# Query-by-key masks moved from TensorE to a masked maximum on VectorE, and the turned causal mask to a selection on GpSimd

**Trace summary.** How to read it: one execution, slowest core, us unless ns; L and a number is a source line. 1 busy time by engine, 2 the same in 40 slices (tenths; PEclk the granted TensorE clock), 3 DMA queues, 4 the chain that set the end, 5 groups by cost and what they waited for, 6 DMA issues and landing times. The chain is left out here.

```text
span 1947.5 us, 44516 instructions
## 1 busy us (share of the span) xinstructions
PE 1595.1 (82%) x15468; PEld 1269.0 (65%) x15468; DVE 1160.1 (60%) x2717; ACT 908.4 (47%) x2675; POOL 753.3 (39%) x1108
## 2 busy tenths in 40 slices
PE   1899998759999980095899999999999568874998
PEld 0576666636666650095788788888887456654998
DVE  5444543633444438965766766767776457666677
ACT  1455544624444430152466656556656546653332
POOL 3633320053233206423555555555555465523000
PEclk9999999869999995598999999999999779995999
DMA  4322220043323205300000000000000045420000
GB/s 108 101 84 84 75 76 12 6 117 86 101 82 98 86 3 179 108 1 1 1 1 2 0 0 0 0 0 0 0 0 1 25 132 141 133 71 1 12 16 16
DMA packets 80636, 95.52 MB, mean 49 GB/s; under 512 B 12030, under 2 KB 71646, under 8 KB 75112
## 3 DMA queue, kind: packets, MB, share of 16 engines
q1 hardware_dynamic: 79048, 88.58, 16.0%
q10 hardware_dynamic: 1440, 4.98, 0.7%
HBM read 71.07 MB, written 21.00 MB: 47 GB/s over the span
## 5 line engine op out<-in xcount | busy, mean ns | idle before, releaser
L641 DVE TENSOR_REDUCE cross_negmax<-cross_scoreA 128x4 f32<-128x512 f32 x256 | 175.9, 689 | 240.9 <-PE cross_scoreA L703 238.9
L1202 POOL TENSOR_TENSOR rot_kz<-rot_cosp,rot_sinp 64x256 f32<-64x256 f32 x256 | 195.7, 764 | 256.4 <-DVE rot_sinp L1295 246.8
L538 ACT ACTIVATE cross_expT<-cross_scoreB 128x512 f32<-128x512 f32 x256 | 151.8, 598 | 177.7 <-PE cross_scoreB L703 177.1
L1243 ACT ACTIVATE rot_probs<-rot_score,rot_negmax 128x128 f32<-128x128 f32 x512 | 181.3, 368 | 52.0 <-DVE rot_negmax L1303 51.6
L641 DVE TENSOR_REDUCE self_negmax<-self_scoreA 128x4 f32<-128x512 f32 x128 | 87.3, 684 | 140.4 <-PE self_scoreA L703 140.4
L1235 ACT COPY rot_pT<-rot_turn 128x512 f32<-128x512 f32 x128 | 75.2, 588 | 184.2 <-PE rot_turn L1380 182.7
L1212 POOL TENSOR_TENSOR rot_probs<-rot_probs,rot_inv 128x512 f32<-128x512 f32 x128 | 133.2, 1041 | 28.5 <-DVE rot_inv L1318 17.6
L1295 DVE SCALAR_TENSOR_TENSOR rot_cosp<-rot_q,v_L_attn_bq,v_rope_cos 128x256 f32<-128x256 f32 x128 | 61.8, 483 | 134.5 <-PE rot_k L898 130.8
L1371 PE MATMUL rot_score<-rot_kz,rot_qT 128*128 128x256 f32 x512 | 132.3, 381 | 0.0
L703 PE MATMUL cross_scoreA<-cross_ks,cross_qs 125*128 125x128 bf16 x1024 | 104.1, 226 | 21.7 <-DMA cross_ks<-mask_scratch 20.5
L703 PEld LDWEIGHTS cross_scoreA<-cross_ks,cross_qs 125*128 125x128 bf16 x1024 | 66.6, 101 | 67.6 <-issue 47.5
(11 more groups left out here) (313 smaller groups left out, 4677.6 us busy)
## 6 DMA issues: line engine op xcount, KB each, us to landing
stack_scratch<-cross_part SPq DMA_DIRECT2D x32, 384.0 KB, 5.0
cross_qs<-stack_scratch SPq DMA_DIRECT2D x64, 192.0 KB
cross_ks<-stack_scratch SPq DMA_DIRECT2D x64, 192.0 KB
stack_scratch<-self_part SPq DMA_DIRECT2D x16, 384.0 KB, 4.6
self_qs<-stack_scratch SPq DMA_DIRECT2D x32, 192.0 KB
self_ks<-stack_scratch SPq DMA_DIRECT2D x32, 192.0 KB
bf_w_up<-in_L_ffn_up_weights SPq DMA_DIRECT2D x9, 512.0 KB, 4.0
bf_w_down<-in_L_ffn_down_weights ACTq DMA_DIRECT2D x9, 512.0 KB, 4.2
```

The source lines that it names most:

```text
L538: act.activation(expT[:, j % 4, :], scoreB[j % 2][:], ACT.Exp).then_inc(exp_done, 1)
L641: dve.tensor_reduce(to, scoreA[u % 2][:].rearrange("p (h k) -> p h k", h=G), AX.X, ALU.max, negate=True).then_inc(max_done, 1)
L1202: pool.tensor_tensor(kz[r, q, k, :, i, :], cosp[r, k % 2, 1, :].rearrange("p (b t) -> p b t", b=2), sinp[r, k % 2, 1, :].rearrange("p (b t ...
L1243: act.activation(probs[:, k % 4, i * S:(i + 1) * S], scoreb[k % 2][:, i * S:(i + 1) * S], ACT.Exp, bias=negmax[:, k % 4, i:i + 1], accum_o ...
```

**Starting point.**

- time, median of 3: 1953.67 us (1953.66 to 1955.98)
- the profiled execution: 1949.28 us, span 1947.5 us
- TensorE matmul busy: 1595.1 us (82%)
- VectorE busy: 1160.1 us (60%)
- ScalarE busy: 908.4 us (47%)
- GpSimd busy: 753.3 us (39%)
- first score of "self" to last: 53.4 to 317.3 us
- first mask product of "cross0" to last: 411.7 to 706.6 us

**Computes.**

```python
# layer 0, self attention (causal); V has 32 columns per head
Q = _split_heads(x, H)
K = _split_heads(x @ Wk + bk, H)
V = _split_heads(x @ Wv + bv, H)
mask = jnp.where(causal, 0.0, -jnp.inf).astype(x.dtype)
scores = jnp.einsum('bhqd,bhkd->bhqk', Q, K) + mask
attn = jax.nn.softmax(scores, axis=-1)
o = jnp.einsum('bhqk,bhkd->bhqd', attn, V)
...
# layer 0, cross attention; bias is an input of 32 x 1 x 128 x 128, here all zeros
q = q * HEAD_DIM ** (-0.5)
logits = jnp.einsum('btnh,bfnh->bnft', k, q) + bias
weights = jax.nn.softmax(logits, axis=-1)
attn = jnp.einsum('bnft,btnh->bfnh', weights, v)
```

**Modification.** In "self" and "cross0", pass A no longer has a mask product. Instead VectorE adds the mask as it takes the maximum: one instruction per head reads the scores from PSUM and the mask from SBUF, writes the negated sum to a bfloat16 tile that nothing reads, and its minimum to one column. In pass B of "self" the causal product goes as well: GpSimd sets the exponentials of hidden keys to zero, in place, and TensorE weighs after that. Pass B of "cross0" keeps its two products. The query-by-key mask of "cross0" is loaded whole to a tile of its own, so the split into two halves on ScalarE and GpSimd handles half as many columns. GpSimd's work is spread over the 8 units of a step, with the selection first in each. The turned causal tile is dropped.

```diff
+        seen = None if kind == "cross1" else sb("seen", [P, 3, G, S], BF16)
...
-            mraw = sb("mraw", [P, 2, 2, W2])
-            mask = sb("mask", [P, LANES, 2, 2, 2, S], F32R)
+            mask_q = sb("mask_q", [P, LANES, 2, S])
+            mraw = sb("mraw", [P, 2, 2, S])
+            mask = sb("mask", [P, LANES, 2, 2, S], F32R)
...
+        MAXES = 8 if kind == "cross1" else 8 * G
...
-                    for i, name in enumerate(("mask_q", "mask_k")):
-                        sp.dma_start(mraw[:, n % 2, i, :].rearrange("p (b k) -> p b k", b=2),
-                                     a[name][:, 2 * n:2 * n + 2, :]).then_inc(mask_loaded[n % 2], 16)
+                    sp.dma_start(mraw[:, n % 2], a["mask_k"][:, 2 * n:2 * n + 2, :]).then_inc(mask_loaded[n % 2], 16)
+                    if has(n - LANES):
+                        sp.wait_ge(max_done, MAXES * (n - LANES + 1))
+                    sp.dma_start(mask_q[:, n % LANES], a["mask_q"][:, 2 * n:2 * n + 2, :]).then_inc(
...
-                pool.wait_ge(max_done, 4 * i + 4)
+                pool.wait_ge(max_done, MAXES // 2 * (i + 1))
...
+            def keep_past(n, j):
+
+                pool.wait_ge(exp_done, 8 * n + j + 1)
+                seen = expT[:, j % 4, :].rearrange("p (h q) -> p h q", h=G)
+                pool.affine_select(out=seen, in_=seen, compare_op=ALU.is_ge, fill=0.0, base=0,
+                                   pattern=[[0, G], [1, S]], channel_multiplier=-1).then_inc(kept, 1)
...
+                for u in range(8):
+                    e, j = second(t, u)
+                    if own and has(e):
+                        keep_past(e, j)
+                    if u == 0 and has(t - 4):
+                        split_max(t - 4, 1)
+                    if u == 2 and kind != "cross0" and has(t):
...
+                    if u == 4 and has(t - 3):
+                        split_max(t - 3, 0)
+                    if u == 5 and has(t):
+                        part_of = lambda k: part[:, t % 2, :, k, :]
...
+                    if u == 6 and has(t):
...
+                    n = t - 2
+                    if u == 7 and masked and has(n):
+                        pool.wait_ge(mask_high, n + 1)
+                        pool.tensor_tensor(mask[:, n % LANES, 1], mraw[:, n % 2], mask[:, n % LANES, 0].bitcast(F32),
+                                           ALU.subtract).then_inc(mask_split, 1)
...
                     if u == 5 and masked and has(n):
-                        act.wait_ge(mask_loaded[n % 2], 32 * (n // 2 + 1))
+                        act.wait_ge(mask_loaded[n % 2], 16 * (n // 2 + 1))
                         if has(n - LANES):
                             act.wait_ge(b_ready, 8 * (n - LANES + 1))
-                        act.copy(mask[:, n % LANES, 0].rearrange("p s b k -> p (s b k)"),
-                                 mraw[:, n % 2].rearrange("p s t -> p (s t)")).then_inc(mask_high, 1)
+                        act.copy(mask[:, n % LANES, 0], mraw[:, n % 2]).then_inc(mask_high, 1)
...
                         to = negmax[:, k % 2, b, G * g:G * g + G] if own else negmax[:, k % 2, b, head(g, 0):head(g, 3) + 1:2]
-                        dve.tensor_reduce(to, scoreA[u % 2][:].rearrange("p (h k) -> p h k", h=G),
-                                          AX.X, ALU.max, negate=True).then_inc(max_done, 1)
+                        if kind == "cross1":
+                            dve.tensor_reduce(to, scoreA[u % 2][:].rearrange("p (h k) -> p h k", h=G),
+                                              AX.X, ALU.max, negate=True).then_inc(max_done, 1)
+                        else:
+                            if masked and u == 0:
+                                dve.wait_ge(mask_q_loaded[k % LANES], 16 * (k // LANES + 1))
+                            hidden = v["causal"][:] if own else mask_q[:, k % LANES, b, :]
+                            for i in range(G):
+                                dve.tensor_tensor_reduce(seen[:, (8 * k + u) % 3, i, :], scoreA[u % 2][:, i * S:(i + 1) * S], hidden, -1.0, 3e38,
+                                                         ALU.add, ALU.min, to[:, i:i + 1]).then_inc(max_done, 1)
...
-            def mask_product(out, n, b, turned):
-                if own:
-                    m = v["causal_t" if turned else "causal"][:].unsqueeze(1).to_broadcast([P, G, S])
-                    pe.matmul(out[:].rearrange("p (h k) -> p h k", h=G), identb[:], m, start=True, stop=False)
-                elif masked:
-                    for k in range(2):
-                        m = mask[:, n % LANES, k, int(turned), b:b + 1, :].to_broadcast([P, G, S])
-                        pe.matmul(out[:].rearrange("p (h k) -> p h k", h=G), v["ident_r"][:], m, start=(k == 0), stop=False)
+            def mask_product(out, n, b):
+                for k in range(2):
+                    m = mask[:, n % LANES, k, b:b + 1, :].to_broadcast([P, G, S])
+                    pe.matmul(out[:].rearrange("p (h k) -> p h k", h=G), v["ident_r"][:], m, start=(k == 0), stop=False)
 
...
                     h = head(g, i)
                     mm = pe.matmul(out[:, i * S:(i + 1) * S], stationary[0:rows, n % LANES, h, b * S:(b + 1) * S],
                                    moving[0:rows, n % LANES, h, b * S:(b + 1) * S],
-                                   start=(kind == "cross1"), stop=(kind == "cross1" or i == G - 1))
+                                   start=alone, stop=(alone or i == G - 1))
                 mm.then_inc(ready, 1)
...
-                    if masked:
-                        pe.wait_ge(mask_split, n + 1)
                 if 8 * n + j >= 2:
-                    pe.wait_ge(max_done, 8 * n + j - 1)
-                mask_product(scoreA[j % 2], n, j // 4, False)
+                    pe.wait_ge(max_done, MAXES // 8 * (8 * n + j - 1))
                 scores(scoreA[j % 2], qs, ks, ROWS_A, n, j, a_ready)
 
             def score_b(n, j):
+                if j == 0 and masked:
+                    pe.wait_ge(mask_split, n + 1)
...
-                mask_product(scoreB[j % 2], n, j // 4, True)
+                if masked:
+                    mask_product(scoreB[j % 2], n, j // 4)
                 scores(scoreB[j % 2], ks, qs, ROWS_B, n, j, b_ready)
...
-                pe.wait_ge(exp_done, 8 * n + j + 1)
+                pe.wait_ge(kept if own else exp_done, 8 * n + j + 1)
```

More of the change, by code:

```diff
@@ L187, in _ @@
             pool.memset(v["causal"][:], 0.0).then_inc(masks_zero, 1)
-            pool.memset(v["causal_t"][:], 0.0).then_inc(masks_zero, 1)
-            pool.wait_ge(masks_zero, 2)
+            pool.wait_ge(masks_zero, 1)
             pool.affine_select(out=v["causal"][:], in_=v["causal"][:], compare_op=ALU.is_ge, fill=MASKED,
                                base=0, pattern=[[-1, S]], channel_multiplier=1).then_inc(masks_ready, 1)
-            pool.affine_select(out=v["causal_t"][:], in_=v["causal_t"][:], compare_op=ALU.is_ge, fill=MASKED,
-                               base=0, pattern=[[1, S]], channel_multiplier=-1).then_inc(masks_ready, 1)
             pool.memset(v["ones"][:], 1.0)
@@ L291, in narrow_attention @@
         ctx_loaded, mask_loaded = several("ctx_loaded", 4), several("mask_loaded", 2)
+        mask_q_loaded = several("mask_q_loaded", LANES)
         stacked = several("stacked", LANES)
@@ L299, in narrow_attention @@
         b_ready, exp_done, pv_done, o_copied = sem("b_ready"), sem("exp_done"), sem("pv_done"), sem("o_copied")
+        kept = sem("kept")
         recip_done, norm_done, spread_done = sem("recip_done"), sem("norm_done"), sem("spread_done")
@@ L405, in _ @@
                         sp.wait_ge(mask_split, n - 1)
-                    for i, name in enumerate(("mask_q", "mask_k")):
-                        sp.dma_start(mraw[:, n % 2, i, :].rearrange("p (b k) -> p b k", b=2),
-                                     a[name][:, 2 * n:2 * n + 2, :]).then_inc(mask_loaded[n % 2], 16)
+                    sp.dma_start(mraw[:, n % 2], a["mask_k"][:, 2 * n:2 * n + 2, :]).then_inc(mask_loaded[n % 2], 16)
+                    if has(n - LANES):
+                        sp.wait_ge(max_done, MAXES * (n - LANES + 1))
+                    sp.dma_start(mask_q[:, n % LANES], a["mask_q"][:, 2 * n:2 * n + 2, :]).then_inc(
+                        mask_q_loaded[n % LANES], 16)
                 if has(t - 3):
@@ L450, in split_max @@
                 pool.tensor_tensor(parts[2], mrest[:], parts[1], ALU.subtract).then_inc(mpart_ready, 1)
-            for t in range(STEPS):
[L453 to L458, removed]
-                    if own:
[L460 to L487, removed]
@@ new lines, in keep_past @@
+            def keep_past(n, j):
[3 more added lines that the diff above has]
+                                   pattern=[[0, G], [1, S]], channel_multiplier=-1).then_inc(kept, 1)
+            for t in range(STEPS):
+                for u in range(8):
[5 more added lines that the diff above has]
```

(44 more changed lines are left out.)

**Predicted.** VectorE was taken to become the bound at 1.76 and 1.71 us per unit; with waits, 1.88 and 1.90 us, saving 23 plus 51, about 74 us. That gave 1880 us, range 1825 to 1985 us.

**Outcome.** The kernel now needs 4.6% less time.

The kernel takes 1864.09 us (median, 1860.13 to 1866.5) against 1953.66 us: a ratio of 0.954, with a 95% interval of 0.952 to 0.956. The profiled execution took 1866.5 us, its span is 1864.8 us. The experiments ran in two series, each with the kernel before beside it (medians 1952.33 and 1954.67 us). A ratio is to the kernel before of the same series; a difference from the changed kernel is one of medians, and the runs of one kernel spread over 3 to 7 us.

What follows compares the result with a forecast made beforehand.

Steps and rivals of the forecast that it cites:

- TensorE as the bound of before: Both changed stages: TensorE sets the pace before; without its mask products it needs 1.62 and 1.75 us per unit, saving 56 plus 70 us.
- VectorE as the new bound: Both stages after the change: VectorE needs 1.76 us per unit in the self attention and 1.71 in the cross attention, setting the pace.
- the price of a masked maximum: VectorE, both stages: an estimated 0.36 us per head with the write, 1.44 us per unit, replacing 0.69 us.
- a second step per head: VectorE's masked maximum writes its result in a 206 ns step: 0.55 us per head, about 2040 us; slower outcome's chance 0.24.
- The self attention, right in size by another way: First stage: VectorE's 1.76 us per unit plus waits gives 1.88 us, against about 2.06 before, saving 23 us.
- the four buffers of the exponentials: Between exponential and weighing: they cover about 0.7 us added by GpSimd's selection, which costs 726 ns and stays under the pace.
- the 51 forecast: Cross attention: VectorE's 1.71 us per unit plus waits gives 1.90 us, against 2.30 before, saving 51 us.
- the allowance of 0.1 to 0.2 us per unit for waits: Both stages: VectorE's bursts, such as a 948 ns reciprocal, that TensorE's two score banks don't cover, added to VectorE's need.

**Why the prediction was right in its time and wrong in its bound.**

**The main cause.** The kernel got 89.6 us faster (1953.66 to 1864.09) because TensorE, which sets the pace of both stages before, has fewer mask products to do: the query-by-key ones are gone in both attentions, and in the self attention the key-by-query one too. For the cross attention this is shown. With its products put back, and all of VectorE's new work left in, the kernel took 1929.88 us: 65.8 of the 89.6 us are gone, 57.9 of them inside the stage. With the change made in that stage alone it took 1887.34 us, 67.3 us below the kernel before of its series. For the self attention no run puts the causal products back; there the cause is read from the traces, in which TensorE was busy 251 of 264 us before and 204 of 246 us after.

**TensorE as the bound of before, right.** The prediction counted products by their starts (0.55 us for the pair in the cross attention) and put TensorE's need there at 1.75 us per unit, and up to 70 us of gain if nothing else bound. The stage went from 294.3 to 234.1 us, which is 1.83 us per unit and 60 us, with TensorE busy 92% of it. The term was a little too large: at full clock a unit took 2.35 us before, 1.87 us after and 2.36 us with the products put back, so the pair was worth 0.48 us rather than the 0.55 by its starts. The low clock at the start of the stage (0.50 for 20 us, the level of 1.2 GHz) doesn't explain that, since these stretches had 1.00; what does is open.

**VectorE as the new bound, wrong.** The prediction made VectorE the engine that paces both stages after the change. The step that failed is the price of a masked maximum: 0.36 us per head, 1.44 us per unit, taken from durations. The durations came out nearly so (286 ns and 83 ns for the step that writes the result), but they overlap: the next head starts 0.21 us after the last, so four take 0.84 us where the one reduction took 0.60 us by its starts. The sum had taken TensorE by starts and VectorE by durations. It put VectorE at 1.71 us per unit in the cross attention; it is busy 150.46 of 235 us, 1.18 us per unit. With the four masked maximums replaced by one reduction the cross attention kept its time (235.6 us against 234.1), so VectorE didn't bind there at all. The Trainium skill, "Perfetto Trace Analysis", section "Optimizing Scalar/DVE Operations", says of the fixed data-access overhead of a VectorE instruction that the profiled latency is about twice the engine-busy time, since the write-acknowledgement half overlaps with the next instruction. The trace agrees in kind: a record of 0.29 us, and the next instruction 0.21 us after its start.

**The rival: a second step per head, there but cheap.** The prediction's way to the slower side was a second step of 206 ns. The step exists, at 83 ns, and runs beside the next head's instruction. The Trainium skill, "VectorE: DVE Perf Modes", section "Two Vector instructions with no wait between them", says that an operation which also writes its accumulator is two instructions; the rows of the profile agree, with 512 of each per stage.

**The self attention, right in size by another way.** The prediction gave it 23 us and the chip 18 to 23 us: 17.8 by the starts in the two traces, 23 by the medians against the run with the change in the other stage alone, whose spread covers the difference. But the stage stays above TensorE's need for waits, not for VectorE's total work (1.30 us per unit busy, where 1.76 was predicted). By their starts the removed products took 56 us of the stage, and TensorE's busy time fell by 48; about 30 us came back as idle time. The largest part stood ahead of the weighing, for VectorE's reciprocal of the sums: this wait rose from 10.0 to 30.6 us. With the reciprocal moved ahead of its unit's masked maximums, and no work taken away, the kernel took 1851.54 us, 12.6 us less, and the stage 13.7 us less. The layer norm's instruction got shorter with it (a median of 410 ns in place of 814), and its part in the 12.6 us isn't parted.

**The selection, covered only in part.** The prediction said that the four buffers of the exponentials cover the longer way through GpSimd's selection. Left out, it gave 5.0 us of the stage, and 5.7 us (232.0 to 226.3) once the reciprocal was out of the way. So it costs some 5 us either way, in the stage's length; the kernel's own time moved by 2.9 us, less than the runs can tell, and by 8.3 us. How it costs them is open in part. It slows VectorE: the layer norm's instruction took a median of 814 ns, and 395 ns without the selection. The Trainium skill, "SBUF — State Buffer", section "Who interferes with whom", says that a VectorE instruction in a 2-port mode and one of GpSimd exclude each other for the whole instruction. The two durations agree with that; that the layer norm's instruction runs in such a mode, no trace shows.

**Not in the sum at all.** 8.5 us came from the way between the two stages. Before, the first scores of the cross attention waited for the split of the mask, which stood behind GpSimd's filling of the tables (14.7 us of waiting at once); afterwards only the key-by-query scores need it, and the first scores waited 7.8 us, for their rows by DMA. With the products and this wait put back, 7.6 us of it went again.

In all: the predicted 1880 us missed by 16 us. The cross attention gave 9 us more than the 51 forecast, the way between the stages 8.5 us more than none, and the self attention nearly its 23 us. The forecast bound was wrong in both stages, and the allowance of 0.1 to 0.2 us per unit for waits, set on top of too high a price, came out near the true time by chance.

**What to carry to other kernels.**

Price both sides of a trade by the same measure: start to start in a run of instructions that wait for nothing. A sum of mean durations counts overlap twice, here 0.37 against 0.21 us. When a pacing engine is relieved, look in its queue for waits that were already there and short (here 10 us in all, for an instruction that stands behind the new work on another engine); they take up the gain, and moving one instruction forward in its queue can return a part of it. And when taking a piece of work away moves the kernel's time by less than its runs spread (2.9 us here), read the length of the stage: it repeats within about 1 us in these traces, and showed 5.0 us. It also showed that the two costs of the self attention add up, where the kernel's times and two ends 0.13 us apart (190.59 and 190.72 us) had made it look as if each hid the other.

**What was not expected of the hardware.**

A VectorE instruction that reads 128x128 scores from PSUM and a mask from SBUF, writes 128x128 in bfloat16 and a minimum per partition starts every 0.21 us, though its two records last 0.29 and 0.08 us. GpSimd's selection of 128x512 in place took 637 ns, less than the 726 ns of the one selection of the same shape in the kernel before, which fills a table.
